# Row maxima of an attention block carried in spare contraction rows of the score matmuls, instead of added by 16-bit matmuls

## The chip, the cores and the metric

One Trainium2 chip, all 8 NeuronCores of it. Each core works on 4 of the 32 graphs, with its own copy of the weights and with no exchange between cores. The metric is the device time in microseconds of one execution, taken on the slowest of the eight cores.

## The reference

Two graph layers on x of 32 x 256 x 128 with an integer adjacency of 32 x 256 x 256. Cut to what matters:

```python
# layer 0: attention with 8 heads of 16, values chosen by the edge's code
scores = einsum('bhid,bhjd->bhij', q, k) / sqrt(16)
attn = softmax(scores, axis=-1)
for r in range(4):
    out = out + einsum('bhij,bhjd->bhid', attn * (adj == r), x @ Wv[r] + bv[r])
x = ln(x + out @ Wo + bo)
x = ln(x + gelu(x @ W1 + b1) @ W2 + b2)
# layer 1: two rounds of graph attention, then a relu block
for W, a in ((W1, a1), (W2, a2)):
    Wh = h @ W
    e = leaky_relu(Wh @ a[:128] + (Wh @ a[128:]).T)
    h = softmax(where(adj > 0, e, -9e15), axis=1) @ Wh
h = ln(x + h)
y = ln(h + relu(h @ w_ff1 + b_ff1) @ w_ff2 + b_ff2)
```

## The kernel before

A core holds its 4 batches b = 0 to 3 on chip from beginning to end. Queries and keys lie transposed, features on the 128 partitions and the 256 tokens in the free dimension. A group of 32 partitions holds two heads of 16 rows. So that a matmul over 32 rows gives the scores of one head, `heads_qk[b]` holds the queries twice, once with the odd heads' rows set to zero and once with the even heads' (slots 0 and 1, written by `keep_q` and `keep_qk` with a column of scales), and the keys once (slot 2, written by `keep_k` for batch 0 and `keep_qk` for the others). Four such 32-row matmuls of the four groups run side by side on TensorE.

The scores are worked out twice. `scores(b, c)` makes them with queries on the partitions, for a chunk c of 128 queries and all 8 heads; `reduce_max` (VectorE, one instruction for half of the heads) takes the negated maximum of each row. Each chunk and half fills one of three pairs of PSUM banks, which all score work shares in the fixed order `SETS`; `banks_free` makes TensorE wait until the readers of three and two units earlier are done. `scores_t(b, c)` makes the scores again with keys on the partitions, ready for the sum over keys, with the negated maximum of the query added. For that the maxima have to lie along the free dimension: `split_max` (GpSimd) cuts each into two bf16 parts, `turn_max` (TensorE) turns them over with bf16 transposes, `max_copy` (ScalarE) copies them to SBUF as `max_t`, and in `scores_t` a 16-bit matmul with the selector `sel` adds both parts to the bank of each head.

Then `exp_unit` (ScalarE) takes the exponential of a 128 x 1024 unit, `mask` (VectorE) keeps the edges with code 1, and `values` (TensorE) sums over keys with two sets of value weights, and at the same time gives the denominators. `spread_denominators` (VectorE), `inverse_denominators` (ScalarE) and `normalize` (VectorE) follow, then `attention_sum`, the norms (`statistics`, `inverse_std`, `norm`, `turn`, `keep_turned`), the gelu block (`hidden`, `hidden_act`, `ff_sum`), the two rounds of graph attention (`front_wh`, `front`, `keep_wh`, `edges_in`, `edges`, `exps`, `weigh`, `back`, `second_input`) and the relu block. `project(b)` makes queries and keys, `make_values(b)` and `keep_values(b)` the values; `count_odd`, `sum_odd` and `check_codes` decide by a sum whether any edge carries a code above 1, and a branch takes the general program if so. `take_signs` and `hide` prepare the mask of the second layer.

Every engine works through its own list of such steps in order; the four lists are written out in the code, one call after another, and semaphores tie them together. A step that waits holds up everything behind it on its engine. ScalarE has its exponentials and its gelu in different function tables, so the list also says when a table is loaded (`gelu_table`, `exp_table`, three times each in both kernels). All input DMAs are issued by SyncE at the start, in a fixed order.

## Time and profile before

| what | value |
|---|---|
| median of 3 runs | 120.94 us (120.49 to 121.13) |
| the profiled execution, its own time | 120.65 us |
| span of its slowest core (core 3) | 118.9 us |
| spans of the eight cores | 117.3 to 118.9 us |
| busy: TensorE / VectorE / ScalarE / GpSimd | 107.7 / 89.7 / 81.0 / 11.7 us |

The span runs from the first to the last instruction of a core. The profiled execution's own time lies 1.75 us above the span of its slowest core. Matmuls overlap, and their ends in the trace are modelled, so that a stretch in which TensorE shows as fully busy may still hold short pauses between steps.

### The profile page before, as it was taken

The page shows a single profiled execution, that of the slowest core. Times are in us where ns is not written, and L with a number is a line of the kernel's source. Part 1 is how long each engine was busy: PE and PEld are TensorE (multiplying, and loading weights), DVE is VectorE, ACT ScalarE, POOL GpSimd, SP SyncE. Part 2 cuts the span into 40 slices and gives each one's busy share as a digit, 9 for nine tenths or more (in the row PEclk, how much of TensorE's full clock was granted, in tenths as well). Part 3 has the DMA queues.
Part 4 walks back from the last instruction along what each step waited for, and adds up shares of the span by engine and source line. Part 5 has one row for each costly group of instructions (what it writes and reads, how often), then busy time and mean ns, then how long its engine had stood idle before and what let it go on. Part 6 is the DMA issues. An engine that isn't in the chain of part 4 may idle for free.

```text
span 118.9 us, 2659 instructions; the slowest of 8 cores (117.3 to 118.9 us)
## 1 busy us (share of the span) xinstructions
PE 107.7 (91%) x1028; PEld 81.7 (69%) x1028; DVE 89.7 (75%) x246; ACT 81.0 (68%) x179; POOL 11.7 (10%) x32
## 2 busy tenths in 40 slices
PE   6999889989999999999999999999998999999900
PEld 6865465645675558657694877898867979989800
DVE  4129996999789977997994694577897868676760
ACT  4164834771395659967799959996899879278410
POOL 7179702000100001000000000000000000000000
PEclk9999999999999999999999999999999999999995
DMA  3899950000000000000000000000000000001111
GB/s 94 175 294 282 307 134 6 0 0 6 0 0 6 3 0 0 6 0 8 0 0 6 0 0 0 0 0 6 0 3 0 0 0 3 6 0 44 50 68 32
DMA packets 2422, 4.56 MB, mean 38 GB/s; under 512 B 227, under 2 KB 1766, under 8 KB 2278
## 3 DMA queue, kind: packets, MB, share of 16 engines
q1 hardware_dynamic: 2406, 4.34, 13.1%
q8 instruction: 10, 0.16, 0.6%
q14 instruction: 6, 0.05, 0.1%
HBM read 3.82 MB, written 0.52 MB: 37 GB/s over the span
## 4 chain that ended last, share of the span: by engine, by line
PE 60%; ACT 19%; DVE 13%; issue 3%; DVEq 0%
PE bank L496 9%; PE pair L478 6%; PE pair L454 6%; DVE row_max L693 5%; PE pair L588 5%; ACT hid L348 4%; PE pair L575 4%; PE bank L588 3%; PE bank L397 3%; PE bank L575 3%; ACT v_base L361 3%; ACT probs L308 3%; ACT hid L355 3%; PE pair L620 3%; DVE probs_one L711 3%
## 5 line engine op out<-in xcount | busy, mean ns | idle before, releaser
L711 DVE SCALAR_TENSOR_TENSOR probs_one<-adj_in,probs 128x1024 f32<-128x1024 int32 x16 | 19.3, 1218 | 2.8 <-ACT probs L308 2.8
L693 DVE TENSOR_REDUCE row_max<-pair 128x4 f32<-128x1024 f32 x16 | 19.1, 1218 | 2.4 <-PE pair L454 2.3
L308 ACT ACTIVATE probs<-pair 128x1024 f32<-128x1024 f32 x16 | 15.9, 1021 | 4.9 <-PE pair L482 4.9
L575 PE MATMUL pair<-heads_qk,w_late 128*128 128x256 f32 x48 | 12.1, 382 | 0.2 <-ACT heads_qk L327 0.2
L588 PE MATMUL pair<-w_late,hid 128*128 128x128 f32 x96 | 12.0, 275 | 0.0
L588 PEld LDWEIGHTS pair<-w_late,hid 128*128 128x128 f32 x96 | 11.4, 192 | 0.1
L348 ACT ACTIVATE hid<-pair,first 128x256 f32<-128x256 f32 x24 | 10.1, 488 | 1.8 <-PE pair L575 1.8
L454 PE MATMUL pair<-heads_qk 32*128 32x256 f32 x128 | 9.2, 399 | 1.6 <-DVE row_max L693 1.4
L478 PE MATMUL pair<-heads_qk 32*128 32x256 f32 x128 | 10.1, 400 | 0.4 <-ACT probs L308 0.2
L496 PE MATMUL bank<-probs,v_base 128*32 128x256 f32 x128 | 10.1, 387 | 0.0
L496 PE MATMUL bank<-probs_one,v_one 128*16 128x256 f32 x128 | 9.9, 379 | 0.0
L575 PEld LDWEIGHTS pair<-heads_qk,w_late 128*128 128x128 f32 x48 | 8.6, 190 | 1.2 <-ACT heads_qk L327 0.4
L454 PEld LDWEIGHTS pair<-heads_qk 32*128 32x128 f32 x128 | 6.0, 184 | 4.7 <-issue 2.4
L786 DVE BATCH_NORM_STATS2 stat<-pair 128x6 f32<-128x128 f32 x24 | 5.9, 287 | 3.7 <-PE pair L588 1.5
L361 ACT ACTIVATE v_base<-hid,neg_top 128x256 f32<-128x256 f32 x16 | 8.0, 504 | 0.5 <-DVE neg_top L840 0.5
L319 ACT ACTIVATE inv_std<-mean_var,eps 128x2 f32<-128x2 f32 x16 | 4.7, 292 | 5.1 <-DVE mean_var L790 4.8
L835 DVE SCALAR_TENSOR_TENSOR hid<-hid 128x256 f32<-128x256 f32 x16 | 6.1, 421 | 2.1 <-ACT hid L355 2.1
L478 PEld LDWEIGHTS pair<-heads_qk 32*128 32x128 f32 x128 | 5.3, 184 | 3.4 <-issue 2.0
L797 DVE TENSOR_SCALAR heads_qk<-pair,mean_var,inv_std 128x128 f32<-128x128 f32 x18 | 6.5, 402 | 0.7 <-ACT inv_std L322 0.7
L840 DVE CUSTOM_DVE_ANT_0 hid<-hid,hidden_bias 128x256 f32<-128x256 f32 x16 | 6.1, 420 | 0.0
L301 ACT COPY max_t<-pair 128x256 bf16<-128x256 bf16 x4 | 1.5, 372 | 6.5 <-PE pair L465 6.5
L496 PEld LDWEIGHTS bank<-probs_one,v_one 128*16 128x16 f32 x128 | 3.9, 97 | 2.8
(140 smaller groups left out, 212.6 us busy)
## 6 DMA issues: line engine op xcount, KB each, us to landing
adj_in<-in_adj_t SPq DMA_DIRECT2D x1, 1024.0 KB, 7.7
w_late<-in_w_late SPq DMA_DIRECT2D x1, 768.0 KB, 11.7
w_late<-in_w_late SPq DMA_DIRECT2D x1, 512.0 KB, 9.2
out_t<-result SPq DMA_DIRECT2D x4, 128.0 KB, 2.0
first<-in_first SPq DMA_DIRECT2D x1, 269.0 KB, 2.9
v_weights<-in_v_first SPq DMA_DIRECT2D x1, 256.0 KB, 4.7
x_rest<-in_x_t SPq DMA_DIRECT2D x1, 256.0 KB, 4.4
v_weights<-in_v_rest SPq DMA_DIRECT2D x1, 256.0 KB, 11.2
```

Of the source, the lines that this page charges most:

```text
L308: nc.scalar.activation(probs[:, b % 2, q, :], pair[at % 3][:].rearrange("p g i -> p (g i)"), ACT.Exp).then_inc(exp_done, 1)
L348: nc.scalar.activation(hid[b][:, c, :], (X_BANK, Y_BANK)[half][b][:, at:at + N], (ACT.Gelu, ACT.Relu)[f], bias=cols[:, col:col + 1]).then_ ...
L361: last = nc.scalar.activation(att[b][:, c, :], edge[b][:, c, :], ACT.Exp, scale=-1.0, bias=neg_top[b][:, c:c + 1], accum_out=total[b][:, c ...
L454: last = nc.tensor.matmul(banks[g][:, N * j:N * j + N], heads_qk[b][two, j, 128 * c:128 * c + 128], heads_qk[b][two, 2, :], start=True, st ...
L478: nc.tensor.matmul(banks[g][:, N * j:N * j + N], heads_qk[b][two, 2, 128 * c:128 * c + 128], heads_qk[b][two, j, :], start=True, stop=False)
L496: last = nc.tensor.matmul(PV_BANK[32 * g:32 * g + m, N * grp:N * grp + N], w, rhs, start=group_start, stop=True, skip_group_check=True)
L575: last = nc.tensor.matmul((X_BANK, Y_BANK)[half][b][:, at:at + N], (w1, wf1)[f][:, 128 * c:128 * c + 128], ff_in[b], start=True, stop=True)
L588: last = nc.tensor.matmul(X_BANK[b][:, 128 * t:128 * t + 128], hid[b][:, c, 128 * t:128 * t + 128], (w2, wf2)[f][:, c, :], start=False, st ...
L693: nc.vector.tensor_reduce(row_max[:, b % 2, c, 2 * half:2 * half + 2, :].rearrange("p g j -> p (g j)"), pair[at % 3][:].rearrange("p g (j ...
L711: nc.vector.scalar_tensor_tensor(out=heads(probs_one[:, q, :]), in0=code, scalar=1.0, in1=src, op0=ALU.is_equal, op1=ALU.mult).then_inc(ma ...
L797: last = nc.vector.tensor_scalar(unit[b][:, c, :], token_sum(b, n, c), mean_var[b][:, c, 0:1], inv_std[b][:, c:c + 1], ALU.subtract, ALU.mult)
L835: nc.vector.scalar_tensor_tensor(out=leaky[b][:, c, :], in0=edge[b][:, c, :], scalar=SLOPE, in1=edge[b][:, c, :], op0=ALU.mult, op1=ALU.ma ...
```

## The change

The 16 rows of a head that are zero in the masked queries (slots 0 and 1) are free. The negated maximum of a query is put into one of them, row 16 of the group for even heads and row 0 for odd heads, and the keys get a 1 in the same row. The product of the two then carries the maximum, and the selector matmuls are dropped. In parts:

- The keys are now kept twice as well (slots 2 and 3 of `heads_qk`), masked, with a 1 in the row that carries the maximum: `keep_k` writes two tiles with two VectorE instructions instead of one, `keep_qk` four tiles with four ScalarE instructions instead of three. A small VectorE instruction makes `k_bias`.
- `reduce_max` writes its 4 numbers 16 elements apart into a zeroed `row_max`, so that a transpose brings each to its row.
- `split_max` (GpSimd) and `max_copy` (ScalarE) are gone. `turn_max` transposes `row_max` itself, in fp32. The new `add_max` (VectorE, two instructions per batch) reads the result from PSUM, multiplies by a column with a 1 in the carrying row, and adds it to each of the query tiles.
- `scores_t` has 8 matmuls per chunk instead of 16. `scores` takes odd heads first, and uses the masked keys.
- The lists of ScalarE, TensorE, VectorE and GpSimd are written anew. Among the moves: `scores(0, 0)` comes before `project(1)` and `scores(0, 1)` before `project(2)`; `take_signs` comes before the first `exp_unit`; the gelu block of batch 1 comes after the first round's `exps(0, 0)`.

The diff, without declarations that only follow from it:

```diff
             def _(pool):
-                def split_max(b):
-                    ...
-                value_weights(); split_biases(); split_max(0); split_max(1); spread_a(); split_max(2); split_max(3)
+                value_weights(); spread_a(); split_biases()
...
             def _(act):
-                    nc.scalar.activation(heads_qk[b][:, 2, :], PROJ_BANK[b][:, N:2 * N], ACT.Identity,
-                                         bias=cols[:, COL_QK + 1:COL_QK + 2]).then_inc(qk_ready, 1)
+                    for odd in range(2):
+                        last = nc.scalar.activation(heads_qk[b][:, 2 + odd, :], PROJ_BANK[b][:, N:2 * N], ACT.Identity,
+                                                    bias=k_bias[:, odd:odd + 1],
+                                                    scale=cols[:, COL_MINE + odd:COL_MINE + odd + 1])
+                    last.then_inc(qk_ready, 1)
-                def max_copy(b):
-                    act.wait_ge(maxt_mm, b + 1)
-                    nc.scalar.copy(max_t[b][:], max_bank(b)[:, 0:N]).then_inc(maxt_ready, 1)
...
+                keep_q(); keep_qk(1); keep_qk(2); count_odd(); keep_qk(3); take_signs(); exp_unit(0, 0)
+                exp_unit(0, 1); exp_unit(0, 2); exp_unit(0, 3); inverse_denominators(0); keep_prepared()
+                exp_unit(1, 0); exp_unit(1, 1); exp_unit(1, 2); inverse_std(0, 0); exp_unit(1, 3); keep_turned(0, 0)
+                gelu_table(); hidden_act(0, 0, 0); hidden_act(0, 0, 1); exp_table(); exp_unit(2, 0); exp_unit(2, 1)
+                inverse_denominators(1); exp_unit(2, 2); exp_unit(2, 3); inverse_std(0, 1); exp_unit(3, 0)
+                exp_unit(3, 1); keep_turned(0, 1); inverse_denominators(2); exp_unit(3, 2); exp_unit(3, 3)
+                inverse_std(1, 0); edges_in(0, 0); keep_turned(1, 0); exps(0, 0); inverse_std(2, 0)
+                inverse_denominators(3); gelu_table(); hidden_act(1, 0, 0); second_input(0); hidden_act(1, 0, 1)
+                exp_table(); inverse_std(3, 0); keep_turned(2, 0); edges_in(0, 1); keep_turned(3, 0)
+                inverse_std(1, 1); gelu_table(); hidden_act(2, 0, 0); hidden_act(2, 0, 1); hidden_act(3, 0, 0)
+                keep_turned(1, 1); hidden_act(3, 0, 1); exp_table(); inverse_std(2, 1); edges_in(1, 0); exps(0, 1)
+                keep_turned(2, 1); exps(1, 0); inverse_std(3, 1); edges_in(2, 0); inverse_std(0, 2); second_input(1)
...
             def _(pe):
+                    for k, j in enumerate((1, 0)):
+                        for g in range(4):
+                            two = slice(32 * g, 32 * g + 32)
+                            last = nc.tensor.matmul(banks[g][:, N * k:N * k + N],
+                                                    heads_qk[b][two, j, 128 * c:128 * c + 128],
+                                                    heads_qk[b][two, 2 + j, :], start=True, stop=True)
...
+                def turn_max(b):
+                    pe.wait_ge(s_max, 4 * b + 4)
+                    ...
+                        last = nc.tensor.transpose(max_bank(b)[:, 128 * c:128 * c + 128],
+                                                   row_max[:, b % 2, c].rearrange("p g k -> p (g k)"), ident[:])
...
                     for j in range(2):
                         for g in range(4):
                             two = slice(32 * g, 32 * g + 32)
-                            nc.tensor.matmul(banks[g][:, N * j:N * j + N], heads_qk[b][two, 2, 128 * c:128 * c + 128],
-                                             heads_qk[b][two, j, :], start=True, stop=False)
-                        for g in range(4):
-                            two = slice(32 * g, 32 * g + 32)
-                            last = nc.tensor.matmul(banks[g][:, N * j:N * j + N], sel[two, j, :], max_t[b][two, :],
-                                                    start=False, stop=True)
+                            last = nc.tensor.matmul(banks[g][:, N * j:N * j + N],
+                                                    heads_qk[b][two, 2 + j, 128 * c:128 * c + 128],
+                                                    heads_qk[b][two, j, :], start=True, stop=True)
...
+                    make_values(2); scores_t(0, 1); make_values(3); scores(2, 0); more_values(more)
+                    values(0, 0, more); values(0, 1, more); values(0, 2, more); scores(2, 1); values(0, 3, more)
+                    turn_max(1); prepare(); scores_t(1, 0); attention_sum(0); scores_t(1, 1); values(1, 0, more)
+                    scores(3, 0); turn(0, 0); values(1, 1, more); hidden(0, 0, 0); turn_max(2); scores(3, 1)
+                    hidden(0, 0, 1); values(1, 2, more); scores_t(2, 0); values(1, 3, more); ff_sum(0, 0, 0)
+                    turn_max(3); ff_sum(0, 0, 1); scores_t(2, 1); values(2, 0, more); values(2, 1, more)
+                    scores_t(3, 0); values(2, 2, more); values(2, 3, more); turn(0, 1); attention_sum(1)
+                    front_wh(0, 0); scores_t(3, 1); values(3, 0, more); values(3, 1, more); front(0, 0)
+                    attention_sum(2); turn(1, 0); values(3, 2, more); values(3, 3, more); hidden(1, 0, 0)
+                    hidden(1, 0, 1); turn(2, 0); back(0, 0); attention_sum(3); front_wh(0, 1); ff_sum(1, 0, 0)
+                    front(0, 1); ff_sum(1, 0, 1); turn(3, 0); hidden(2, 0, 0); hidden(2, 0, 1); hidden(3, 0, 0)
+                    turn(1, 1); hidden(3, 0, 1); ff_sum(2, 0, 0); ff_sum(2, 0, 1); front_wh(1, 0); front(1, 0)
+                    ff_sum(3, 0, 0); turn(2, 1); ff_sum(3, 0, 1); front_wh(2, 0); front(2, 0); back(0, 1); back(1, 0)
...
-                project_part(0); project_part(1); project(1); scores(0, 0); project(2); scores(0, 1); project(3)
-                scores(1, 0); make_values(0); scores(1, 1); sum_odd(); turn_max(0); make_values(1); scores_t(0, 0)
-                make_values(2); scores_t(0, 1); make_values(3)
+                project_part(0); project_part(1); scores(0, 0); project(1); scores(0, 1); project(2); scores(1, 0)
+                project(3); scores(1, 1); turn_max(0); make_values(0); sum_odd(); scores_t(0, 0); make_values(1)
...
             def _(dve):
                 def keep_k():
                     dve.wait_ge(first_mm, 2)
-                    nc.vector.tensor_scalar(heads_qk[0][:, 2, :], FIRST_BANK[1][:, 0:N], cols[:, COL_QK + 1:COL_QK + 2],
-                                            None, ALU.add).then_inc(first_qk, 1)
+                    dve.wait_ge(q_bias_ready, 2)
+                    for odd in range(2):
+                        last = nc.vector.tensor_scalar(heads_qk[0][:, 2 + odd, :], FIRST_BANK[1][:, 0:N],
+                                                       cols[:, COL_MINE + odd:COL_MINE + odd + 1],
+                                                       k_bias[:, odd:odd + 1], ALU.mult, ALU.add)
+                    last.then_inc(first_qk, 1)
...
+                def add_max(b):
+                    dve.wait_ge(maxt_mm, b + 1)
+                    for j in range(2):
+                        last = nc.vector.scalar_tensor_tensor(out=heads_qk[b][:, j, :], in0=max_bank(b)[:, 0:N],
+                                                              scalar=cols[:, COL_TOP + j:COL_TOP + j + 1],
+                                                              in1=heads_qk[b][:, j, :], op0=ALU.mult, op1=ALU.add)
+                    last.then_inc(maxt_ready, 1)
...
+                    spread_denominators(0, more); add_max(1); normalize(0); reduce_max(2, 1, 1); mask(1, 0)
+                    statistics(0, 0); mask(1, 1); norm(0, 0); reduce_max(3, 0, 0); reduce_max(3, 0, 1); mask(1, 2)
+                    add_max(2); reduce_max(3, 1, 0); mask(1, 3); reduce_max(3, 1, 1); spread_denominators(1, more)
+                    mask(2, 0); add_max(3); normalize(1); mask(2, 1); statistics(0, 1); mask(2, 2); mask(2, 3)
+                    norm(0, 1); mask(3, 0); spread_denominators(2, more); hide(); statistics(1, 0); normalize(2)
+                    mask(3, 1); keep_wh(0, 0); mask(3, 2); norm(1, 0); mask(3, 3); edges(0, 0); statistics(2, 0)
+                    spread_denominators(3, more); norm(2, 0); weigh(0, 0); normalize(3); keep_wh(0, 1)
+                    statistics(3, 0); norm(3, 0); statistics(1, 1); edges(0, 1); norm(1, 1); statistics(2, 1)
+                    keep_wh(1, 0); norm(2, 1); edges(1, 0); weigh(0, 1); statistics(3, 1); keep_wh(2, 0); weigh(1, 0)
...
                 keep_k(); reduce_max(0, 0, 0); reduce_max(0, 0, 1); reduce_max(0, 1, 0); reduce_max(0, 1, 1)
-                reduce_max(1, 0, 0); keep_values(0); reduce_max(1, 0, 1); check_codes(); reduce_max(1, 1, 0)
-                reduce_max(1, 1, 1)
+                reduce_max(1, 0, 0); reduce_max(1, 0, 1); reduce_max(1, 1, 0); add_max(0); keep_values(0)
+                check_codes(); reduce_max(1, 1, 1)
```

## Rows read from the trace of the kernel before

**Rows 1.** The page: busy us, share of the span, instructions of each engine.
```profile
PE 107.7 (91%) x1028; PEld 81.7 (69%) x1028; DVE 89.7 (75%) x246; ACT 81.0 (68%) x179; POOL 11.7 (10%) x32
```
**Rows 2.** Busy time by stretch: start:end, length, engines, granted clock, DMA.
```profile
25.00:30.00 5.00, 4.50 (x78) 2.30 (x69) 5.00 (x5) 1.28 (x2) 0.00 (x0) 1.00 0.02 3
...
35.00:40.00 5.00, 5.00 (x73) 2.68 (x72) 4.85 (x10) 3.08 (x7) 0.00 (x0) 1.00 0.02 5
...
70.00:75.00 5.00, 4.54 (x27) 3.50 (x26) 2.57 (x10) 4.61 (x11) 0.00 (x0) 1.00 0.00 0
```
**Rows 3.** Timeline of core 0: start, duration, engine, line, operation.
```profile
4.15 0.60 PE L403 MATMUL bank<-first 128*128 128x256 f32 x2
4.59 0.59 PE L403 MATMUL pair<-first 128*128 128x256 f32 x2
...
19.64 1.23 DVE L711 SCALAR_TENSOR_TENSOR probs_one<-adj_in,probs 128x1024 f32<-128x1024 int32 x1 [0.90 <-ACT probs L308]
...
113.20 0.61 DVE L816 SCALAR_TENSOR_TENSOR result<-heads_qk,inv_std,rows 128x128 f32<-128x128 f32 x2
```
**Rows 4.** Timeline of core 3, its landmarks, with the wait before them.
```profile
5.06 1.06 PE L403 MATMUL pair<-first 128*128 128x256 f32 x2
...
5.91 1.62 PE L413 MATMUL bank<-x_rest,first 128*128 128x256 f32 x4
...
6.16 0.48 DVE L676 TENSOR_SCALAR heads_qk<-pair,first 128x256 f32<-128x256 f32 x1 [2.05 <-PE pair L403]
...
7.46 1.15 PE L454 MATMUL pair<-heads_qk 32*128 32x256 f32 x16
...
8.68 4.85 DVE L693 TENSOR_REDUCE row_max<-pair 128x4 f32<-128x1024 f32 x4 [2.04 <-PE pair L454]
...
19.51 1.94 ACT L308 ACTIVATE probs<-pair 128x1024 f32<-128x1024 f32 x2 [1.92 <-PE pair L482]
...
20.65 1.23 DVE L711 SCALAR_TENSOR_TENSOR probs_one<-adj_in,probs 128x1024 f32<-128x1024 int32 x1 [0.90 <-ACT probs L308]
...
36.70 1.15 PE L454 MATMUL pair<-heads_qk 32*128 32x256 f32 x16
...
56.77 0.71 PE L478 MATMUL pair<-heads_qk 32*128 32x256 f32 x8
...
83.18 1.13 PE L620 MATMUL pair<-v_base,v_one 128*128 128x256 f32 x4
...
114.19 0.62 DVE L816 SCALAR_TENSOR_TENSOR result<-heads_qk,inv_std,rows 128x128 f32<-128x128 f32 x2
```
**Rows 5.** The chain that ended last: start, duration, engine, output, line.
```profile
18.82 0.11 PE pair L482 x4
...
43.47 0.11 PE pair L465 x2
...
65.97 1.09 ACT v_base L361 x4
...
82.98 0.22 PE pair L564 x2
```
**Rows 6.** Groups by line and shape: count, busy us, mean ns, idle before.
```profile
L711 DVE SCALAR_TENSOR_TENSOR probs_one<-adj_in,probs 128x1024 f32<-128x1024 int32 x16 | 19.3, 1218 | 2.8 <-ACT probs L308 2.8
L693 DVE TENSOR_REDUCE row_max<-pair 128x4 f32<-128x1024 f32 x16 | 19.1, 1218 | 2.4 <-PE pair L454 2.3
...
L338 ACT ACT_TABLE_LOAD x3 | 3.8, 1283 | 0.1
...
L281 ACT ACTIVATE heads_qk<-bank,q_bias,first 128x256 f32<-128x256 f32 x6 | 3.1, 559 | 3.0 <-PE bank L413 3.0
...
L685 DVE TENSOR_TENSOR v_one<-bank,v_weights 128x256 f32<-128x256 f32 x4 | 1.7, 416 | 0.0
...
L295 ACT ACTIVATE hidden_bias<-adj_in,mhalf 128x2048 bf16<-128x2048 int32 x1 | 2.0, 1992 | 0.0
L301 ACT COPY max_t<-pair 128x256 bf16<-128x256 bf16 x4 | 1.5, 372 | 6.5 <-PE pair L465 6.5
```

More of the change, by code:

```diff
@@ L908 @@
     scale = np.stack([even, 1 - even]) * np.float32(DH ** -0.5)
-    part_row = np.arange(D) % 32
-    pick = np.stack([(part_row == j) | (part_row == 2 + j) for j in range(2)]).astype(np.float32)
+    mine = np.stack([even, 1 - even])
+    top = np.stack([np.arange(D) % 32 == 16 - 16 * j for j in range(2)]).astype(np.float32)
     take = np.zeros((2, D), np.float32)
```

158 lines of the change are left out of this document (53 added, 105 removed).

## The prediction

> **What bounds the kernel now.** I read the page's busy times first, then the busy times by stretch, the landmarks of two cores, the chain that ended last, and the groups by line. TensorE is busy 107.7 of 118.9 us [rows 1]: the engine the change relieves. But a share is an average. Between 25 and 30 us VectorE is busy all 5.00 us and TensorE 4.50; from 35 to 40 TensorE is full and VectorE at 4.85; from 70 to 75 ScalarE with 4.61 is ahead of TensorE with 4.54 [rows 2]. So there are three stages: an opening set by VectorE, a middle where TensorE and VectorE are both nearly full, and a later part, 60 to 85 us, in which TensorE is full on average but single steps hang on ScalarE's list.
>
> Two cores show how a delay travels. Core 0 masks first at 19.64 and starts its last VectorE step at 113.20, 93.56 us later [rows 3]; core 3 does the same at 20.65 and 114.19, 93.54 later [rows 4]. What the opening loses or wins therefore reaches the end whole, and the slowest core is one whose opening is late. Core 3's is late because its first projections are slow: the two keys' instructions and the next two stand 0.85 us apart (5.06 and 5.91) [rows 4], against 0.44 on core 0 (4.15 and 4.59) [rows 3]: the lower and the upper of the two clock levels, 1.2 and 2.4 GHz.
>
> **The change part by part.** TensorE. A selector group of four costs 0.11 us of the chain [rows 5]; there are 16 (4 batches, 2 chunks, 2 head sets), so 1.8 us go. Two bf16 transposes cost 0.11 in the chain, two fp32 ones elsewhere 0.22 [rows 5]: 4 x 0.11 = 0.44 come back. Net 1.3 us. The other score matmuls keep their shape, so they are costed at no change; their TensorE time is the cover, and no other work needs to hide them.
>
> ScalarE. Four copies at 372 ns go, 1.5 us. Three more scaled activations come, 559 ns alone [rows 6] and about 0.47 when they follow each other, so 1.4 us: a balance in busy time, but moved into the opening.
>
> GpSimd. The split leaves the path. GpSimd is busy 11.7 us of the span [rows 1], so its time is worth nothing; only its latency ahead of the turn is, and the new step on VectorE takes that place.
>
> VectorE. `add_max` is not in the trace. The nearest row with a PSUM and an SBUF operand and the same 128x256 shape is 416 ns [rows 6], two of them being issued 0.33 apart. I take 0.66 us of the queue and 0.75 to the result, 4 x 0.66 = 2.6 us in all. From below, if the whole of it fell into waits VectorE has anyway (2.8 us ahead of the masks and 2.4 ahead of the maxima [rows 6]), it would cost nothing; from above 4 x 0.83 = 3.3 with no overlap. I take the middle, since the walk below finds room for part. The second `keep_k` tile is 0.36 to 0.48 us, from 0.48 [rows 4]. `k_bias` comes after the first DMA, over 2 us before the keys need it (6.16, a wait of 2.05 ends there [rows 4]); that wait hides it, else it would cost about as much as a small VectorE instruction, under 0.5. The maxima's new strides are costed at nothing, as the read of 1024 elements per row sets the 1218 ns [rows 6]; if not, 16 of them would suffer, on VectorE, in the worst stage.
>
> No DMA moves in SyncE's queue. GpSimd's `spread_a` and `split_biases` change places, both long before use.
>
> Now the walk: each list in its new order, with durations of the trace (about 1.14 us of queue for a mask, 1.2 for a maximum, 1.0 for an exponential, 1.08 for a score set without selectors, 1.0 for a `values`), times those of core 3.
>
> *Start.* `scores(0, 0)` no longer waits behind `project(1)`. It needs both key tiles: 6.16 + 0.36 + 0.48 and the hop give 7.10, against 7.46 [rows 4]. Gain 0.36; the first maximum at 8.32 for 8.68.
>
> *Opening.* The maxima follow as before. ScalarE now does `keep_qk(1)` to 11.3, `keep_qk(2)` 11.8 to 13.8, `count_odd` to 15.9, `keep_qk(3)` to 17.8 and `take_signs` (1992 ns [rows 6]) to 19.8, and only then the first exponential, for 19.51 [rows 4]. `sum_odd` waits for `keep_qk(3)`, and `scores_t(0, 0)`, `make_values(1)` (18.2, 19.3) queue behind it; so the first mask starts at 21.1 for 20.65. Then VectorE runs without a break, and batch 1's `add_max` stands behind three maxima and the denominators: `scores_t(1, 0)` starts at 31.9, where TensorE idles 1.1 us for it. TensorE has caught up by `scores(3, 0)`: 36.8 for 36.70 [rows 4]. Sum so far about 0: the 0.36 won at the start and all the selectors saved until here are spent.
>
> *Middle.* To `scores_t(3, 1)` the order feeds TensorE with two waits of 0.3 to 0.4 us (for `norm(0, 0)` and for `normalize(1)`). It starts at 56.3 for 56.77 [rows 4]: 0.45 ahead, about what three sets without selectors (3 x 0.22) less two turns (0.22) save.
>
> *Late.* Batch 1's gelu block now stands behind `exps(0, 0)` on ScalarE. The last mask ends near 62.1; then `edges` 1.45, `exps` 1.09 [rows 5], a standard deviation 0.5 and a norm 0.7 must pass before `turn(2, 0)`, and `weigh` before `back(0, 0)`; TensorE has only two hidden matmul groups left to do and waits 0.4 and 0.45 us. Then a table load of 1283 ns [rows 6], `hidden_act(1, 0, 0)`, and the second input behind it; after the next pair of loads `turn(3, 0)` is 0.35 late, `turn(2, 1)` 0.9 (its standard deviation needs the exponential table back), `front_wh(2, 0)` 0.45 (its input is queued behind `exps(0, 1)`). With smaller ones these waits make 3.1 us; before, the same stretch leaves about 1.6 by the sum of its steps. So 1.5 is lost and a selector pair of 0.2 saved: `back(1, 0)` at 85.0 for 83.18 [rows 4], of which 0.9 is work done ahead (`front_wh` and `front` of batch 2), leaving +0.9.
>
> *Tail.* The same work in nearly the same order, taken at no difference; its TensorE steps cover the other engines' differences.
>
> Sum: -0.36 + 0.43 - 0.5 + 1.3 = **+0.9 us**. The span of 118.9 becomes 119.8, the profiled execution's 120.65 becomes 121.55; the median shown lies 0.29 above that execution, so **121.8 us**. Less than 0.5%, 0.6 us, is about what a measurement of this kernel can't tell from no change.
>
> **The rivals.**
>
> *The late waits don't appear* (faster). The walk's middle shows the lists can feed TensorE, and short hops are rounded up in it. If TensorE stays the bound after 36.7, it ends 0.5 ahead at least, and up to 0.36 + 1.3 = 1.7 if the opening's waits vanish too: 119.2 to 120.4, say 120.0. It decides once the waits after `exps(0, 0)` sum to less than 2 us. For it: TensorE at 91% [rows 1]. Against it: VectorE's 4.85 of 5 [rows 2] before any addition.
>
> *The walk is right in kind and half too long.* Late loss 0.7 instead of 1.3, opening as walked: 121.1, no change that can be told.
>
> *The clock stays down over the first scores* (slower still). On core 3 `project(1)` kept TensorE at work from 5.91 to 7.46, and within that time the spacing reached the upper level: four instructions at 0.43 would end 1.7 us on, they took 1.55 to the next step [rows 4]. In the new order TensorE stands idle from about 6.1 to 7.1 just there. If the clock has not risen by then, the first score set takes 2.2 us for 1.1, and the slowest core loses 1.1: 122.9. Cores like core 0, up by 4.15 [rows 3], are untouched, but then they aren't the slowest. The Trainium skill (TensorE: Matmul & The Clock Gate, section Part 1: The HAM clock gate) speaks against the move: full clock comes only after sustained matmul work, so idling delays it. That agrees with core 3's rise coming only after the warm-up matmuls and two projections; by it the sum would be +2.0, without it +0.9.
>
> **How the numbers follow.** Forecast, +0.4 to +1.6 around 121.8 (121.3 to 122.5): 0.35. Clock: 0.18, 122.9. Half the loss, or pieces that cancel: 0.22, 121.1. Late waits absent: 0.25, 120.0. The range for eight in ten runs from inside the faster case to inside the clock's: 119.7 to 123.1, which also holds VectorE's bounds (2.6 less, 0.7 more, of which the opening passes about half). Below 120.3: 0.25; within 0.5%: 0.26 (the third case and the forecast's lower edge); slower 0.49.
>
> **What would show it.** No selector group, 8 fp32 turns at 0.22 a pair, VectorE's busy time up by 2.5 to 3.5, TensorE's down by 1 to 1.8. The first scores on the latest cores at about 7.1 with the maxima after 8.3 (else, with the clock down, a set of over 2 us); the first mask 0.4 to 0.5 later than before; `scores_t(1, 0)` with an idle of about 1 us before it; `scores_t(3, 1)` earlier than 56.77; then TensorE idle ahead of `turn(2, 0)`, `back(0, 0)` and `turn(2, 1)`. I am wrong if `add_max` is far from 0.75, if ScalarE's early list runs faster than walked, or if the waits after 62 us are covered.

## The result, and the profile after

The changed kernel took 123.02 us in the median of 4 runs (122.67 to 123.43), the kernel before 120.72 (120.03 to 121.13): a ratio of 1.0206, 95% interval 1.0169 to 1.0243. That is 2.3 us slower where 0.9 was forecast. The direction and the range held; the size did not. Here and below, medians and ranges take in every execution of a kernel, and ratios only those in which neither half of the chip was in a slower state.

The page of the changed kernel (busy us, share of the span, instructions; the span is 121.5 us) answers to [rows 1]:

```profile
PE 106.8 (88%) x964; PEld 80.6 (66%) x964; DVE 92.5 (76%) x256; ACT 81.6 (67%) x178; POOL 9.5 (8%) x22
```

VectorE gained 2.8 us, as intended. TensorE shows 0.9 us less than before; but this page is that of core 1, whose first score matmuls are slow (below), and on core 0, without them, it is busy 105.2 us, 2.5 less. With such a spread the busy time doesn't test the 1.3 us of the sum. On both cores TensorE is now busy for 88% of the span and not 91%: it waits more than it was relieved.

Groups by line of the changed kernel (count, busy us and mean ns, idle before) answer to [rows 6]. L686 is `add_max`, L657 `keep_k`, L449 `turn_max`, L678 the maxima, L271 the keys' activations:

```profile
L678 DVE TENSOR_REDUCE row_max<-pair 128x4 f32<-128x1024 f32 x16 | 19.1, 1219 | 3.1 <-PE pair L438 3.1
...
L686 DVE SCALAR_TENSOR_TENSOR heads_qk<-pair,first,heads_qk 128x256 f32<-128x256 f32 x8 | 3.5, 476 | 0.0
...
L657 DVE TENSOR_SCALAR heads_qk<-pair,first,k_bias 128x256 f32<-128x256 f32 x2 | 1.0, 539 | 2.0 <-PE pair L387 2.0
...
L271 ACT ACTIVATE heads_qk<-bank,k_bias,first 128x256 f32<-128x256 f32 x6 | 3.1, 573 | 0.0
...
L449 PE MATMUL pair<-ident,row_max 128*128 128x128 f32 x8 | 1.7, 289 | 0.0
```

The single prices are close to those of the sum: 1219 ns for a maximum with its new strides against 1218 before; two key tiles in 1.0 us where 0.84 was taken; an addition 476 ns, a pair of which takes 0.87 us to its result where 0.75 was taken.

Two cores tell the rest. Both have slow first projections, as core 3 of before had in [rows 4]. This is core 0's timeline (start, duration, engine, line, operation, idle before it and what ended it):

```profile
7.21 1.15 PE L438 MATMUL pair<-heads_qk 32*128 32x256 f32 x16 [1.09 <-DVE heads_qk L657]
...
8.42 1.23 DVE L678 TENSOR_REDUCE row_max<-pair 128x4 f32<-128x1024 f32 x1 [1.27 <-PE pair L438]
...
21.05 1.22 DVE L705 SCALAR_TENSOR_TENSOR probs_one<-adj_in,probs 128x1024 f32<-128x1024 int32 x1
...
31.85 1.15 PE L460 MATMUL pair<-heads_qk 32*128 32x256 f32 x16 [0.99 <-DVE heads_qk L686]
...
36.68 1.15 PE L438 MATMUL pair<-heads_qk 32*128 32x256 f32 x16
...
56.76 1.15 PE L460 MATMUL pair<-heads_qk 32*128 32x256 f32 x16
58.34 0.64 PE L475 MATMUL bank<-probs,v_base 128*32 128x256 f32 x8 [0.44 <-DVE mixed L770]
...
81.42 0.44 PE L543 MATMUL pair<-ident,heads_qk 128*128 128x128 f32 x2 [0.66 <-DVE heads_qk L791]
...
82.74 0.71 PE L580 MATMUL pair<-gw,x_rest 128*128 128x130 f32 x4
83.29 0.60 PE L592 MATMUL pair<-x_rest,ga 128*128 128x256 f32 x2
...
84.83 1.11 PE L599 MATMUL pair<-v_base,v_one 128*128 128x256 f32 x4
86.48 0.44 PE L543 MATMUL pair<-ident,heads_qk 128*128 128x128 f32 x2 [0.53 <-DVE heads_qk L791]
...
89.81 1.13 PE L599 MATMUL pair<-v_base,v_one 128*128 128x256 f32 x4 [0.82 <-DVE v_one L845]
...
92.54 0.71 PE L580 MATMUL pair<-gw,heads_qk 128*128 128x130 f32 x4 [0.55 <-ACT heads_qk L352]
...
115.82 0.61 DVE L810 SCALAR_TENSOR_TENSOR result<-heads_qk,inv_std,rows 128x128 f32<-128x128 f32 x2
```

In the order of the fence these are the first scores, the first maximum, the first mask, `scores_t(1, 0)`, `scores(3, 0)`, `scores_t(3, 1)`, the first `values` of batch 3, `turn(2, 1)`, `front_wh(2, 0)`, `front(2, 0)`, `back(1, 0)`, `turn(3, 1)`, `back(2, 0)`, `front_wh(2, 1)` and the last step. Up to `scores_t(3, 1)` core 0 is level with core 3 of before: 56.76 against 56.77 [rows 4]. At `back(1, 0)` it is 1.65 us behind (84.83 against 83.18), and it ends 1.63 behind (115.82 against 114.19). TensorE's largest new idle times behind `scores_t(3, 1)` are the ones in brackets from 81.42 on; `front_wh(2, 0)` and `front(2, 0)`, 0.98 us from 82.74 to 83.72, stood behind `back(1, 0)` before.

Core 1, the slowest, has a second loss at the very start:

```profile
5.06 1.06 PE L387 MATMUL pair<-first 128*128 128x256 f32 x2
...
6.16 1.00 DVE L657 TENSOR_SCALAR heads_qk<-pair,first,k_bias 128x256 f32<-128x256 f32 x2 [2.00 <-PE pair L387]
...
7.21 2.09 PE L438 MATMUL pair<-heads_qk 32*128 32x256 f32 x16 [1.09 <-DVE heads_qk L657]
...
9.23 1.79 PE L397 MATMUL bank<-x_rest,first 128*128 128x256 f32 x4
...
9.37 2.36 DVE L678 TENSOR_REDUCE row_max<-pair 128x4 f32<-128x1024 f32 x2 [2.21 <-PE pair L438]
...
117.09 0.61 DVE L810 SCALAR_TENSOR_TENSOR result<-heads_qk,inv_std,rows 128x128 f32<-128x128 f32 x2
```

Its first scores take 2.09 us, not 1.15: they run at the lower level (1.2 GHz), although the granted-clock column shows 1.00 for this stretch too, so the level is read from the durations. The first maximum is 0.95 us later than on core 0, the first mask 1.25, the last step 1.27. Core 4 shows the same; the other six cores do not. The executions that had a core with a span of 121.2 us or more took 123.31 and 123.43, the two without one 122.67 and 122.73.

So there were two candidates for the missing 1.4 us (2.3 less 0.9): the clock over the first scores, and the late lists. A third was VectorE's additions themselves.

### The profile page after: what moved, and what is told of

Same layout as the page of the kernel before. It is cut to its first block, busy times and chain, and to the rows that moved or that the text cites. A ratio compares the mean times of both kernels' runs of the same rounds, so it can differ in the third digit from the quotient of the medians.

```text
span 121.5 us, 2529 instructions; the slowest of 8 cores (118.6 to 121.5 us)
## 1 busy us (share of the span) xinstructions
PE 106.8 (88%) x964; PEld 80.6 (66%) x964; DVE 92.5 (76%) x256; ACT 81.6 (67%) x178; POOL 9.5 (8%) x22
## 4 chain that ended last, share of the span: by engine, by line
PE 38%; DVE 29%; ACT 22%; issue 7%; DVEq 0%
DVE probs_one L705 10%; PE pair L567 5%; ACT hid L333 4%; PE pair L554 4%; DVE row_max L678 4%; PE pair L438 3%; DVE heads_qk L791 3%; PE bank L381 3%; PE bank L475 3%; PE bank L554 2%; ACT v_base L346 2%; PE bank L397 2%; PE pair L605 2%; ACT L326 2%; ACT L323 2%
## 5 line engine op out<-in xcount | busy, mean ns | idle before, releaser
L678 DVE TENSOR_REDUCE row_max<-pair 128x4 f32<-128x1024 f32 x16 | 19.1, 1219 | 3.1 <-PE pair L438 3.1
L438 PEld LDWEIGHTS pair<-heads_qk 32*128 32x128 f32 x128 | 6.5, 201 | 5.6 <-DVE heads_qk L657 1.8
L460 PEld LDWEIGHTS pair<-heads_qk 32*128 32x128 f32 x128 | 5.8, 184 | 2.8 <-issue 1.2
L298 ACT ACTIVATE denom_r<-denom 128x512 f32<-128x512 f32 x4 | 2.5, 626 | 7.2 <-DVE denom L764 7.2
L475 PEld LDWEIGHTS bank<-probs,v_base 128*32 128x32 f32 x128 | 3.1, 108 | 5.2 <-issue 3.5
L267 ACT ACTIVATE heads_qk<-bank,q_bias,first 128x256 f32<-128x256 f32 x6 | 3.1, 565 | 4.9 <-PE bank L397 4.9
```

The source lines that it names most:

```text
L438: last = nc.tensor.matmul(banks[g][:, N * k:N * k + N], heads_qk[b][two, j, 128 * c:128 * c + 128], heads_qk[b][two, 2 + j, :], start=True ...
L460: last = nc.tensor.matmul(banks[g][:, N * j:N * j + N], heads_qk[b][two, 2 + j, 128 * c:128 * c + 128], heads_qk[b][two, j, :], start=True ...
L475: last = nc.tensor.matmul(PV_BANK[32 * g:32 * g + m, N * grp:N * grp + N], w, rhs, start=group_start, stop=True, skip_group_check=True)
L678: nc.vector.tensor_reduce(row_max[:, b % 2, c, 4 * half:4 * half + 4, 0], pair[at % 3][:].rearrange("p g (j i) -> p (g j) i", j=2), AX, AL ...
```

## The experiments

Twelve kernels were run, in three groups of four; beside them the kernel before stood at 120.83, 120.95 and 120.93 us. "From the first maximum" means the time from its start to the start of the last `finish`. On cores at full clock, and on which TensorE doesn't wait for a late piece of x, it is 105.5 us before and 107.4 after. (Before, it waits 0.40 to 1.15 us for x on cores 0, 4, 5 and 7, and the time there is 105.7 to 106.5.) Diffs are against the changed kernel where nothing else is said.

### The start

**Dummy matmuls ahead of the first scores.**

```diff
-project_part(0); project_part(1); scores(0, 0); project(1)
+project_part(0); project_part(1); keep_busy(4); scores(0, 0); project(1)
```

> The changed kernel with four more warm-up matmuls (128x128, fp32, into a bank that the next projection overwrites) between the keys' projection and the first scores, so that TensorE does not stand idle there. Theory A (three parts: on the late cores the clock stays at its lower level over the first scores and the next projection, about 1.25 us; the later lists add waits, about 1.9 us; the mechanism itself costs little): no core shows a first score set of 2.09 us, the latest first maximum starts near 8.4 instead of 9.4, and the time falls by 0.8 to 1.3, to about 122.0 (1.010 to 1.013 of before). Theory B (the loss is VectorE's added work, wherever it stands, and the clock's rise hits some core in every order): unchanged at 123.0 within 0.4.

Measured: 122.60 us (122.47 to 122.85), ratio 1.0147 (1.0122 to 1.0171). No core has a slow first set. From the first maximum it is 107.4, as without the edit. On cores 3 and 6 the first scores start at 7.21, as on core 1 of the changed kernel, and take 1.15 us. The clock at the start is therefore worth about 0.006 of the ratio, 0.7 us of the median: theory A's mechanism, just under its size. It may be a little more, since four dummies are too many on the latest cores, one of whose first maxima is at 8.87. The larger part of the loss stays.

**The projection back in its place.**

```diff
-project_part(0); project_part(1); scores(0, 0); project(1); scores(0, 1)
+project_part(0); project_part(1); project(1); scores(0, 0); scores(0, 1)
```

> The changed kernel with the projection of batch 1 put back ahead of the first scores, as the kernel before has it; nothing else. Theory A (TensorE's clock falls because it stands idle while VectorE drains the two tiles, and the projection filled that gap): no core shows the set of 16 at 2.09 us, the first maximum comes at 7.9 to 8.6 us on every core, and the whole is at 122.0 to 122.5 us, ratio 1.010 to 1.014, about as with the dummy matmuls. Theory B (the early scores are worth more than the clock, since they bring the first maximum 0.5 us or more forward): 122.8 to 123.4 us, ratio 1.017 to 1.022.

Measured: 122.62 us (122.09 to 122.85), ratio 1.0131 (1.0099 to 1.0163), no slow first set, first maxima at 7.40 to 8.76: theory A, by the ratio. Useful work in the gap does the same as dummy work, so it is the idle time that matters, and not which step comes first.

**The same order in the kernel before** (diff against that).

```diff
-project_part(0); project_part(1); project(1); scores(0, 0); project(2)
+project_part(0); project_part(1); scores(0, 0); project(1); project(2)
```

> The kernel before with one call moved: the first scores ahead of the projection of batch 1, as in the changed kernel; it keeps its single key tile. Theory A (any idle time of TensorE just there leaves the clock down): the sets of 16 at 2.0 us or more show on some cores whose first data is late, and the time is 121.2 to 121.9 us, ratio 1.003 to 1.009. Theory B (it takes the longer idle time that two key tiles make; with one tile the gap is only about 0.5 us and the scores start earlier): no such set, the first maximum up to 0.4 us earlier on late cores, 120.4 to 120.9 us, ratio 0.996 to 1.000.

Measured: 121.21 us (120.55 to 122.42), ratio 1.0015 (0.9991 to 1.0040), between the theories. One core of eight, core 5, has the slow set; its timeline:

```profile
6.16 0.48 DVE L676 TENSOR_SCALAR heads_qk<-pair,first 128x256 f32<-128x256 f32 x1 [2.04 <-PE pair L403]
6.70 2.09 PE L454 MATMUL pair<-heads_qk 32*128 32x256 f32 x16 [0.58 <-DVE heads_qk L676]
...
8.86 1.22 DVE L693 TENSOR_REDUCE row_max<-pair 128x4 f32<-128x1024 f32 x1 [2.21 <-PE pair L454]
```

An idle time of 0.58 us ahead of the scores is enough on this core, so theory B, that it takes the longer gap of two key tiles, falls. Against this loss stands a gain: core 0, whose first projections are slow too, has the set in 1.15 us and starts it at 6.75, where core 3 of before has 7.46 [rows 4]. By the time the two about cancel.

### VectorE's additions and TensorE's relief, each alone

**The kernel before without adding the maxima.** It leaves out the selector matmuls, so the exponentials are taken without the shift. The diff is against the kernel before.

```diff
-                                             heads_qk[b][two, j, :], start=True, stop=False)
-                        for g in range(4):
...
-                            last = nc.tensor.matmul(banks[g][:, N * j:N * j + N], sel[two, j, :], max_t[b][two, :],
-                                                    start=False, stop=True)
+                                             heads_qk[b][two, j, :], start=True, stop=True)
```

> The kernel before without the sixteen selector groups in the transposed scores; maxima, split, turn and copy all stay and are waited for, and their values are not added. Measures what TensorE's 1.8 us are worth in the old lists. If TensorE is the bound from 27 us on, as the page's 91% suggests: 1.2 to 1.8 less, 119.0 to 119.5. If the opening and the late part hang on VectorE's and ScalarE's lists, as the stages suggest: 0.4 to 1.0 less, about 120.0.

Measured: 120.34 us (119.78 to 120.87), ratio 0.9960 (0.9938 to 0.9982); from the first maximum 105.1. The 1.8 us of TensorE's work that the change removes are worth 0.4 to 0.5 us, the lower edge of what was expected if other lists set the time.

**The kernel before with eight idle additions** (diff against that).

```diff
+                def idle_add(b):
+                    for j in range(2):
+                        nc.vector.scalar_tensor_tensor(out=dump[:, 2 * b + j, :], in0=w_early, ...)
...
-                    spread_denominators(0, more); reduce_max(2, 1, 1); ...
+                    idle_add(1); spread_denominators(0, more); reduce_max(2, 1, 1); ...
```

> The kernel before, unchanged but for eight VectorE instructions that nothing reads (a multiply-add of two 128x256 tiles held in SBUF, into a scratch tile), in pairs at the places that the additions of the maxima have in the run with the old lists. The computation is unchanged. Theory A (what the old lists lose to the new mechanism is mostly the later readiness of the sums, a chain of turn, copy and addition ahead of TensorE): VectorE's own time is mostly hidden, +0.2 to +0.6 us, ratio 1.002 to 1.005. Theory B (VectorE's queue sets the time in the first half, so that every addition is paid): 8 x 0.4 to 0.45 us = 3.3 us of work, of which about half or more is paid, +1.5 to +2.5 us, ratio 1.012 to 1.020.

Measured: 121.85 us (121.28 to 122.47), ratio 1.0070 (1.0044 to 1.0097), above theory A and below theory B. The group by line:

```profile
L700 DVE SCALAR_TENSOR_TENSOR dump<-first 128x256 f32<-128x256 f32 x8 | 3.5, 478 | 0.0
```

The 3.5 us of VectorE's time cost 0.85 us of the kernel. Against the 0.5 us that TensorE's relief brings, the exchange is a loss of some 0.35 us before any list is changed, if the two add up.

**The new mechanism in the old lists.** The calls of `max_copy` are dropped and those of `add_max` put in; the order of all other calls is that of the kernel before.

```diff
-                    spread_denominators(0, more); add_max(1); normalize(0); reduce_max(2, 1, 1); mask(1, 0)
+                    add_max(1); spread_denominators(0, more); reduce_max(2, 1, 1); mask(1, 0); normalize(0)
...
```

> The new mechanism with the lists of the kernel before: its order of TensorE and ScalarE word for word without the dropped copies, its order of VectorE with add_max put in behind the maxima that it needs (0 ahead of the last maximum of batch 1, 1 ahead of the first denominators, 2 behind the third maximum of batch 3, 3 behind the second mask of batch 2). Theory A: the lists and the start were the loss, so this lands within 0.6 of before, 120.2 to 121.3, with the first scores at their old place. Theory B: VectorE's added 3 us stay on the path of the opening and the middle, 122.2 or more.

Measured: 122.65 us (122.50 to 124.11), ratio 1.0177 (1.0134 to 1.0220); from the first maximum 107.5. On core 7, its slowest, `scores_t(3, 1)` starts 49.81 us behind the first maximum, where it is 48.09 before (core 3) and 48.34 after (core 0). TensorE's waits in this kernel (us in total, times, longest) show why:

```profile
PE pair L461 <- DVE heads_qk L687: 1.6, 3, 0.6
```

`scores_t` waits three times for an addition. By the time this is theory B; but idle additions cost only 0.85 us, so the larger part is that TensorE waits for the sums. The new early lists remove 1.5 us of this; the new lists as a whole bring nothing, since the end is where it was. So the late part must have lost what the early part won.

### The late lists

**The late lists of before.** The changed kernel up to `scores_t(3, 1)`, with the three lists of before from there on.

```diff
 front_wh(0, 0); scores_t(3, 1)
-values(3, 0, more); values(3, 1, more); front(0, 0); attention_sum(2); turn(1, 0); ...
+values(3, 0, more); turn(1, 0); attention_sum(2); hidden(1, 0, 0); front(0, 0); ...
```

> The changed kernel up to the last transposed score set (57 us), and the old order of TensorE, ScalarE and VectorE behind it; both orders have done the same work at that point. Theory A: the waits of the new late lists vanish, 1.2 to 1.8 us, so 121.2 to 121.8, with the slow start still in it. Theory B: within 0.4 of 123.0, as the same VectorE work has been added ahead of that point.

Measured: 121.43 us (120.82 to 124.16), ratio 1.0052 (1.0017 to 1.0086); from the first maximum 106.05. Core 2, `scores_t(3, 1)`, `back(1, 0)`, `front_wh(1, 1)`, `norm(3, 1)`, `turn(3, 1)` and the end:

```profile
56.77 1.15 PE L461 MATMUL pair<-heads_qk 32*128 32x256 f32 x16
...
83.48 1.13 PE L600 MATMUL pair<-v_base,v_one 128*128 128x256 f32 x4
...
85.32 0.61 PE L581 MATMUL pair<-gw,heads_qk 128*128 128x130 f32 x4
...
85.82 0.72 DVE L793 TENSOR_SCALAR heads_qk<-pair,mean_var,inv_std 128x128 f32<-128x128 f32 x2
...
86.67 0.38 PE L544 MATMUL pair<-ident,heads_qk 128*128 128x128 f32 x2
...
114.50 0.61 DVE L812 SCALAR_TENSOR_TENSOR result<-heads_qk,inv_std,rows 128x128 f32<-128x128 f32 x2
```

From the same 56.77 it is at `back(1, 0)` 1.35 us and at the end 1.32 us ahead of the changed kernel's core 0. This is theory A, the largest single part of the loss, and it is shown by exchange. By the ratios it is 1.9 us; the difference isn't assigned. The lists of three engines change at once here and in the next two runs, so the runs don't separate the share of each.

**Only the tail of before,** behind `back(1, 0)`.

```diff
 back(0, 1); back(1, 0)
-turn(3, 1); front_wh(1, 1); front(1, 1); front_wh(3, 0); front(3, 0); turn(0, 2); back(2, 0)
+front_wh(1, 1); turn(0, 2); front(1, 1); turn(3, 1); hidden(0, 1, 0); front(3, 0); front_wh(3, 0)
...
```

> The changed kernel up to back(1,0); behind it the last stretch of all three lists as the kernel before orders it. Theory A (the work done ahead of back(1,0) is lost again behind it, by the order of the tail): the time from the first maximum to the last finish falls from 107.4 by 0.5 to 0.9, the whole to 122.1 to 122.5 us, ratio 1.011 to 1.014. Theory B (the late lists lose ahead of back(1,0), in the stretch from the last masks to it, and the tail only hands that on): 122.8 to 123.1 us, ratio 1.017 to 1.020, and the first maximum to the last finish stays at 107.2 to 107.6.

Measured: 123.73 us (122.78 to 125.72), ratio 1.0194 (1.0144 to 1.0243): no gain, theory B by the ratio. Two of its cores have a slow first set. Core 7, which has none, `back(1, 0)`, `front_wh(1, 1)` and the end:

```profile
84.85 1.12 PE L601 MATMUL pair<-v_base,v_one 128*128 128x256 f32 x4
86.71 0.71 PE L582 MATMUL pair<-gw,heads_qk 128*128 128x130 f32 x4 [0.74 <-ACT heads_qk L352]
...
115.83 0.61 DVE L812 SCALAR_TENSOR_TENSOR result<-heads_qk,inv_std,rows 128x128 f32<-128x128 f32 x2
```

`back(1, 0)` is 1.37 us later than with all late lists of before, and `front_wh(1, 1)` behind it 1.39 later, although `front_wh` and `front` of batch 2 are already done here. It waits for the second input, which ScalarE copies from what `back(1, 0)` has made, and so starts 1.86 us behind it here and 1.84 there. The work done ahead gave TensorE idle time and no more: from `back(1, 0)` to the end it takes 30.98 us here and 31.02 with nothing done ahead.

**Only the middle of before,** from `scores_t(3, 1)` to `back(1, 0)`.

```diff
 back(0, 1); turn(2, 1); back(1, 0)
-front_wh(2, 0); front(2, 0); front_wh(1, 1); turn(0, 2); front(1, 1); turn(3, 1); ...
+front_wh(2, 0); front(2, 0); turn(3, 1); front_wh(1, 1); front(1, 1); ...
```

(against the run with all late lists of before)

> The complement of the run with the old tail: the changed kernel up to scores_t(3,1), the lists of the kernel before from there to back(1,0), and behind it the changed kernel's own tail. Theory A (the late loss arises between the last scores and back(1,0), where TensorE waits for turn(2,1) and what follows, and the tail's order is no part of it): from the first maximum to the last finish 106.0 to 106.4, the whole 121.3 to 121.8 us, ratio 1.004 to 1.008, as with all late lists of before (1.0052). Theory B (each of the two late pieces fits only its own other half, so that a mixed list keeps the loss): 107.0 to 107.5 and 122.4 to 123.0 us, ratio 1.012 to 1.018.

Measured: 122.79 us (122.35 to 125.60), ratio 1.0148 (1.0112 to 1.0184): theory B. Core 2, `back(1, 0)`, `norm(3, 1)`, `turn(3, 1)`, `back(2, 0)`, `front_wh(2, 1)`, end:

```profile
83.44 1.13 PE L599 MATMUL pair<-v_base,v_one 128*128 128x256 f32 x4
...
85.82 0.70 DVE L793 TENSOR_SCALAR heads_qk<-pair,mean_var,inv_std 128x128 f32<-128x128 f32 x2
...
86.57 0.44 PE L543 MATMUL pair<-ident,heads_qk 128*128 128x128 f32 x2 [1.12 <-DVE heads_qk L793]
...
89.90 1.13 PE L599 MATMUL pair<-v_base,v_one 128*128 128x256 f32 x4 [0.60 <-DVE v_one L847]
...
92.64 0.60 PE L580 MATMUL pair<-gw,heads_qk 128*128 128x130 f32 x3 [0.55 <-ACT heads_qk L352]
...
115.91 0.61 DVE L812 SCALAR_TENSOR_TENSOR result<-heads_qk,inv_std,rows 128x128 f32<-128x128 f32 x2
```

Here `back(1, 0)` is early, and yet `turn(3, 1)` starts at 86.57, as on core 0 of the changed kernel (86.48), for it waits for batch 3's norm. That norm starts at 85.82 here and at 85.82 with all late lists of before, so it is TensorE's own order that uncovers the wait: the list of before reaches `turn(3, 1)` at 86.67 without one, because five other steps stand ahead of it, and the new tail puts it third. With 2.3 us of waits from here on it takes 32.47 us from `back(1, 0)` to the end. So each half of the new late lists loses on its own, by a late `back(1, 0)` or by an uncovered `turn(3, 1)`, and the two losses lie over each other.

### Together

**Three dummy matmuls and the late lists of before.**

```diff
-project_part(0); project_part(1); scores(0, 0); project(1)
+project_part(0); project_part(1); keep_busy(3); scores(0, 0); project(1)
```

> The changed kernel with the late lists of the kernel before and with three dummy matmuls, instead of four, ahead of the first scores. Theory A (the loss is the clock over the first scores plus the late lists, and the two add up): the run with the late lists alone was at 1.0052 and the dummy matmuls gave back 0.006, so 120.5 to 120.9 us, ratio 0.998 to 1.001, with no first set above 1.2 us on any core. Theory B (the cores that are late at the start are not those that end last once the lists are right): no gain over the late lists alone, 121.3 to 121.6 us, ratio 1.004 to 1.007.

Measured: 121.12 us (120.58 to 121.41), ratio 1.0007 (0.9986 to 1.0028), no slow set: theory A by the ratio. The clock and the late lists add up.

**The projection back and the late lists of before.** The edit at the start is that of the second run above.

> The changed kernel with the late lists of before and with the projection of batch 1 back ahead of the first scores. Theory A (clock and late lists add up and nothing else is left): the late lists took 0.015 off the ratio and the projection 0.007 off, so 1.0206 less 0.022 is 0.998: 120.5 to 121.0 us, ratio 0.996 to 1.001, no first set above 1.2 us. Theory B (the additions on VectorE keep a cost of their own): 121.2 to 121.8 us, ratio 1.003 to 1.008.

Measured: 121.16 us (120.77 to 121.58), ratio 1.0015 (0.9994 to 1.0036): between the theories, and like the run before it.

**First scores by halves,** with two dummy matmuls and the late lists of before.

```diff
-                    for odd in range(2):
-                        last = nc.vector.tensor_scalar(heads_qk[0][:, 2 + odd, :], ...)
-                    last.then_inc(first_qk, 1)
+                    for odd in (1, 0):
+                        nc.vector.tensor_scalar(heads_qk[0][:, 2 + odd, :], ...).then_inc(first_k, 1)
...
+                        if b == 0 and c == 0:
+                            pe.wait_ge(first_q, k + 1)
+                            pe.wait_ge(first_k, k + 1)
```

> The changed kernel with the late lists of before, two dummy matmuls ahead of the first scores, and the first scores released by halves: the tiles of the odd heads are made first on ScalarE and VectorE and signalled one by one, so four matmuls start while the other tiles are made. Theory A (the opening reaches the end whole, so what the first maximum gains counts in full): the first maximum on late cores at 7.8 to 8.1 for 8.4, no slow set, 120.2 to 120.8 us, ratio 0.994 to 0.999. Theory B (the halves are no gain, since VectorE or the second half's tiles end as late as before): as with three dummy matmuls and the late lists, 120.9 to 121.3 us, ratio 0.999 to 1.003.

Measured: 120.86 us (120.36 to 121.43), ratio 0.9989 (0.9967 to 1.0010). Core 5, dummies, key tiles, first scores, first maximum, end:

```profile
5.91 1.06 PE L381 MATMUL bank<-ones_w 128*128 128x128 f32 x4
6.16 0.99 DVE L660 TENSOR_SCALAR heads_qk<-pair,first,k_bias 128x256 f32<-128x256 f32 x2 [2.10 <-PE pair L387]
6.91 1.18 PE L440 MATMUL pair<-heads_qk 32*128 32x256 f32 x16
...
8.16 1.23 DVE L680 TENSOR_REDUCE row_max<-pair 128x4 f32<-128x1024 f32 x1 [1.00 <-PE pair L440]
...
114.19 0.61 DVE L812 SCALAR_TENSOR_TENSOR result<-heads_qk,inv_std,rows 128x128 f32<-128x128 f32 x2
```

The scores start before the second key tile is done, and the first maximum is at 8.16, 0.26 us earlier than on a late core of the two runs before; the end moves with it. The ratio lies at the border of the two theories, and its gain over those runs is inside the intervals. It is the lowest ratio that the new mechanism reached, and level with the kernel before; no version measured here beats it by more than its interval, but for the one that leaves the maxima out.

## Why the prediction was wrong in size

The walk of the lists held to about 0.1 us as far as `scores(3, 0)`, and to 0.5 us until `back(1, 0)`. Predicted times against core 0 (full clock) and core 1 of the changed kernel, in us:

| step | predicted | core 0 | core 1 |
|---|---|---|---|
| first scores | 7.10 | 7.21 | 7.21 |
| first maximum | 8.32 | 8.42 | 9.37 |
| first mask | 21.1 | 21.05 | 22.30 |
| `scores_t(1, 0)`, idle before it | 31.9, 1.1 | 31.85, 0.99 | 33.10, 0.99 |
| `scores(3, 0)` | 36.8 | 36.68 | 37.93 |
| `scores_t(3, 1)` | 56.3 | 56.76 | 58.00 |
| `back(1, 0)` | 85.0 | 84.83 | 86.10 |
| last step | 115.1 (114.19 + 0.9) | 115.82 | 117.09 |

*Start, -0.36.* Half right. Two key tiles took 1.00 us to their end where 0.84 was taken, so the gain on a late core at full clock is 0.26 against core 3. On cores 1 and 4 the rival came true, and the first maximum is 0.69 later than core 3's in [rows 4] instead of 0.36 earlier. That rival's mechanism and price (1.1; measured 0.95 at the maximum and 1.27 at the end) were about right. It was taken as all or nothing, though, a case with a chance of 0.18, while it strikes some late cores of some executions and takes about 0.7 us of the median (the first two experiments). That its 122.9 lies next to the measured 123.02 is luck: it is made of 0.9 and 1.1, and the measured time of about 1.6 to 2.0 and 0.7 or less. The same holds for the range, which contains the result by its upper end alone.

The Trainium skill (TensorE: Matmul & The Clock Gate, section Part 1: The HAM clock gate) says that activity releases the throttle and that what the chip looks at is not aligned with the kernel's start. The runs agree with the first: with matmuls in the gap no first set is slow. The trace agrees with the second: cores 0 and 1 have the same TensorE timeline up to 7.21, and one runs the first set in 1.15 us and the other in 2.09.

*Opening, +0.43, and middle, -0.5.* The opening agrees to 0.1 us. The middle gave nothing: 56.76 for 56.77. Prediction and trace differ by 0.46 here. TensorE's waits don't explain it, as the only one listed between `scores(3, 0)` and `scores_t(3, 1)` is 0.44 us where two of 0.3 to 0.4 were walked; which costs of steps were too small isn't shown. The busy times from the first maximum to `scores_t(3, 1)` show what the exchange did (start:end, length, then TensorE, weight loads, VectorE, ScalarE, GpSimd), on core 3 before and core 0 after:

```profile
8.68:56.77 48.09, 45.57 (x571) 29.42 (x571) 43.12 (x61) 31.37 (x48) 6.99 (x17) 1.00 0.17 48
...
8.42:56.76 48.34, 44.81 (x520) 29.24 (x520) 45.80 (x69) 32.53 (x49) 6.84 (x11) 1.00 0.16 50
```

TensorE was the fuller engine and VectorE now is. The run without selectors and the one with idle additions put the whole exchange at +0.35 us, not a gain.

*Late, +1.3.* `back(1, 0)` came within 0.2 of the walk, by luck: the stretch from `scores_t(3, 1)` was walked 0.6 too long and began 0.46 too early. It lost 1.66 (28.07 against 26.41 [rows 4]). Of this 0.98 is the work done ahead, and 0.93 are waits of TensorE (1.26 listed on core 0 against 0.33 before, where the prediction took 3.1 against 1.6); the selectors give 0.2 back. The largest wait is the one ahead of `turn(2, 1)`, 0.66 for 0.9 predicted; those predicted ahead of `turn(2, 0)` and `back(0, 0)` are nearly absent.

*The failing step: "of which 0.9 is work done ahead", with the tail "taken at no difference".* From `back(1, 0)` to the last step it took 31.01 us before and 30.99 after: the 0.9 was not returned at all. The prediction booked TensorE's finished work as time won, as if TensorE alone set the time behind `back(1, 0)`. Before, it has two listed waits there (core 3):

```profile
89.64 1.13 PE L575 MATMUL bank<-heads_qk,w_late 128*128 128x256 f32 x4 [0.56 <-ACT hid L348]
...
96.38 0.71 PE L601 MATMUL pair<-gw,heads_qk 128*128 128x130 f32 x4 [0.24 <-ACT heads_qk L367]
```

That is 0.80 us, so it looks like the bound; but the steps hang on `back(1, 0)` by way of the second input, and on batch 3's norm, and other work covered those waits. With `front_wh(2, 0)` and `front(2, 0)` done earlier and the new order behind, `turn(3, 1)` (0.53), `back(2, 0)` (0.82) and `front_wh(2, 1)` (0.55) stand uncovered: 1.90 us, 1.10 more than before, for 0.98 us less work. The run with only the tail of before shows the same in the old order. Nor was the tail's order nearly the same: with nothing done ahead it takes 32.47 us against 31.02 in the old order. A run that moves those two steps alone wasn't made.

With the credit at nothing the same walk gives +1.8 at full clock. Measured are +1.6 in the trace (115.82 against 114.19), made of -0.26 at the start, +0.25 from there to `scores_t(3, 1)`, +1.66 to `back(1, 0)` and nothing behind it. In the two executions without a core of 121.2 us it is +2.0; the difference of 0.35 isn't assigned. The executions with such a core took 0.7 more, and the median lies between them.

*The rivals on the other side* did not come. "Late waits absent" hoped that better lists would keep TensorE the bound; even with the late lists of before and no slow set, the new mechanism only draws level. From the first maximum it then takes 106.05 us against 105.5, so it costs about 0.5 us of its own; in the run by halves a first maximum 0.52 us earlier than core 3's before (8.16 for 8.68) makes up for it.

## What to carry to other kernels

A piece of work moved ahead of a late step is worth time only if its engine is the bound behind that step; ask what the work was covering there, and who waits for the late step. When a dependence gets longer near the start, look at what TensorE does meanwhile: a gap as short as the writing of one key tile can leave the first scores at about half speed, and an independent projection in that gap costs less than it saves. Relief on an engine that is 91% busy should be priced by leaving the work out once: here 1.8 us of TensorE's work were worth 0.5.

## What the runs showed of the hardware

Whether TensorE is at full clock for the first scores is not decided by the kernel's own timeline. In the profiles, the first set took 2.09 us on 5 of 40 cores of the five kernels that leave TensorE idle between the keys' projection and that set, for 0.58 to 1.09 us (two each in the changed kernel and in the one with the old tail, one in the kernel before with the scores moved), and on none of 72 cores of the nine that put matmuls there and leave at most 0.42 us idle. It looks like a rise that comes late and not like a fall: the five are among the 15 cores of the first kind whose second projection, too, ran at the lower level to its end (1.06 us), and none of the other 25 is slow. Of the nine kernels 26 cores had such a second projection, and none had a slow set.

VectorE's multiply-add of 128x256 takes 476 ns with one operand in PSUM and 478 ns with both in SBUF, so taking the turned maxima straight from PSUM is no dearer for VectorE than from SBUF.
